# Graph diffusion on one core: the far stalks of two tiles in eight come from a matmul and a block mask instead of a gather

**Profile.** The page is one execution under the profiler, slowest core; times in us unless marked ns, Lnnn a source line. Parts: engine busy times, 40 slices in busy tenths (PEclk is TensorE's granted clock), DMA queues, the critical chain, the costliest instruction groups (busy, mean ns, idle before and its releaser), DMA issues. The chain is left out here.

```text
span 7785.9 us, 190111 instructions
## 1 busy us (share of the span) xinstructions
PE 6560.5 (84%) x42474; PEld 4862.5 (62%) x42475; DVE 5606.4 (72%) x21305; ACT 4284.1 (55%) x12598; POOL 4948.3 (64%) x4940
## 2 busy tenths in 40 slices
PE   8977777777775999999999999997788888888885
PEld 6765565655564777877777777777444444444443
DVE  6777777777776888888888888887555555555555
ACT  0133333333333666666666666654777777777776
POOL 0177777777775666666656666650777777777771
PEclk9978778777777999999999999996898888888887
DMA  4011111111113555555555555574100000010012
GB/s 148 12 37 40 38 38 39 38 38 39 38 38 102 167 167 163 163 162 169 163 162 164 166 165 167 163 161 87 16 14 13 14 14 14 13 14 14 13 14 69
DMA packets 653457, 633.25 MB, mean 81 GB/s; under 512 B 186808, under 2 KB 568351, under 8 KB 653216
## 3 DMA queue, kind: packets, MB, share of 16 engines
q0 software_dynamic: 211328, 358.86, 18.9%
q1 hardware_dynamic: 413664, 246.43, 11.1%
q10 hardware_dynamic: 28224, 25.70, 1.0%
HBM read 540.28 MB, written 90.16 MB: 81 GB/s over the span
## 5 line engine op out<-in xcount | busy, mean ns | idle before, releaser
L799 POOL DMA_INDIRECT attend_kv<-kv_dram,attend_rec x1680 | 1735.9, 1033 | 1157.4 <-PE attend_sum_ps L1082 648.7
L1443 POOL DMA_INDIRECT diffuse_far<-stalks_dram,diffuse_rec x1680 | 1666.7, 992 | 695.8 <-issue 510.1
L591 POOL DMA_INDIRECT records_dram<-sort_rec,sort_row x1564 | 1541.1, 985 | 524.9 <-issue 468.4
L1556 PE MATMUL diffuse_flow_ps<-diffuse_placed,diffuse_dst_hot 128*128 128x392 f32 x3360 | 1638.7, 604 | 232.9 <-DVE diffuse_placed L1519 232.4
L1082 PE MATMUL attend_sum_ps<-attend_kv,attend_hot 128*128 128x272 f32 x3360 | 1129.9, 422 | 109.0 <-DVE attend_kv L932 93.5
L576 ACT ACTIVATE sort_table<-sort_table_ps 128x98 f32<-128x98 f32 x1568 | 399.8, 255 | 1311.4 <-PE sort_table_ps L535 1228.4
L1519 DVE SCALAR_TENSOR_TENSOR diffuse_placed<-all_row,diffuse_of,diffuse_differs 128x392 f32<-128x392 f32 x1680 | 1010.4, 623 | 0.1
L499 PE MATMUL sort_other_ps<-all_ident,sort_src_f 128*128 128x128 f32 x1568 | 580.0, 370 | 456.1 <-DVE sort_junk_r L458 444.9
L953 DVE TENSOR_TENSOR all_sums<-all_sums,attend_sum_ps 128x272 f32 x1680 | 728.4, 434 | 249.0 <-PE attend_sum_ps L1082 240.1
L538 PE MATMUL sort_first_ps<-sort_table,sort_hot_pT 128*128 128x98 f32 x3136 | 866.7, 367 | 0.1
L1556 PEld LDWEIGHTS diffuse_flow_ps<-diffuse_placed,diffuse_dst_hot 128*128 128x128 f32 x3360 | 569.5, 213 | 258.1 <-DVE diffuse_placed L1519 237.6
(11 more groups left out here) (225 smaller groups left out, 14600.9 us busy)
## 6 DMA issues: line engine op xcount, KB each, us to landing
attend_q<-queries_dram SPq DMA_DIRECT2D x1680, 64.0 KB
attend_kv<-kv_dram,attend_rec POOLq DMA_INDIRECT x1680
diffuse_far<-stalks_dram,diffuse_rec POOLq DMA_INDIRECT x1680
records_dram<-count_blank SPq DMA_DIRECT2D x30, 868.0 KB, 18.7
attend_rec<-records_dram SPq DMA_DIRECT2D x210, 124.0 KB
diffuse_rec<-records_dram SPq DMA_DIRECT2D x210, 124.0 KB
records_dram<-sort_rec,sort_row POOLq DMA_INDIRECT x1564
kv_dram<-sort_kv ACTq DMA_DIRECT2D x98, 192.0 KB
```

Of the source, the lines that this page charges most:

```text
L591: nc.gpsimd.indirect_dma_start(rec_dram[:, :], bass.IndirectOffsetOnAxis(ap=row[0:parts, h, j:j + 1], axis=0), rec[0:parts, h, j], None).t ...
L799: nc.gpsimd.indirect_dma_start(kv[:, turn.slot, t, 0:DH + DIM], None, kv_dram[:, :], bass.IndirectOffsetOnAxis(ap=rec[:, turn.slot, t, DST ...
L1443: nc.gpsimd.indirect_dma_start(far[:, turn.slot, t], None, stalks_dram[:, :], bass.IndirectOffsetOnAxis(ap=rec[:, turn.slot, t, DST:DST + ...
L1556: nc.tensor.matmul(flow_ps[:, :, :], dst_hot[:, turn.slot, t], placed[:, t], start=False, stop=False).then_inc(tile_into, 1)
```

**Starting point.**

| | before |
|---|---|
| median of 3 runs | 7781.73 us (7780.46 to 7795.36) |
| profiled execution, time | 7787.61 us |
| profiled execution, span | 7785.9 us |
| PE busy | 6560.5 us (84%) |
| DVE busy | 5606.4 us (72%) |
| ACT busy | 4284.1 us (55%) |
| POOL busy | 4948.3 us (64%) |

**Reference program.**

```python
x_stalk = x @ W_r + b_r                     # 12500 x 4
diff = x_stalk[dst] - x_stalk[src]
out = jnp.zeros_like(x_stalk)
out = out.at[dst].add(diff)
out = out.at[src].add(-diff)
out = out @ W_o + b_o
return jax.nn.gelu(out, approximate=False)
```

**Modification.** In each group the stalks of the first LOOKED = 2 tiles are no longer gathered; GpSimd starts six indirect DMAs for each group instead of eight. For each of the two tiles of the next group TensorE transposes the f32 one-hot of the far node's place (at tile step t = 1), ScalarE copies both transposes to bf16, and TensorE multiplies each by the stalks of all nodes, in three bf16 parts of 392 columns (at t = 6). VectorE then keeps, for each edge, the columns of its own block (two masks of 392 elements, read from PSUM) and sums over the blocks (one reduce of 784 elements into the two tiles' part of `far`). `differs` of the next group waits for that sum as well as for the gathers. The layout of `stalk_parts` has the part ahead of the block, and the near reads take their operand from it with a stride.

```diff
+    LOOKED = 2
-    stalk_parts = k.sb("stalk_parts", [P, NB, 3, STALK], BF16)
+    stalk_parts = k.sb("stalk_parts", [P, 3, NB, STALK], BF16)
+    dstT = k.sb("dstT", [P, LOOKED, P], BF16)
+    chosen = k.sb("chosen", [P, LOOKED, NB, STALK])
+    dstT_ps = k.ps("dstT_ps", [P, 4, P])
+    rows_ps = [k.ps(f"rows_ps{u}", [P, NB, STALK]) for u in range(LOOKED)]
...
             # GpSimd
-                for t in range(G):
+                for t in range(LOOKED, G):
                     nc.gpsimd.indirect_dma_start(far[:, turn.slot, t], None, stalks_dram[:, :],
...
             # ScalarE, step
+                if inside(1):
+                    act.wait_ge(dst_turned, after.g + 1)
+                    need(act, rows_read, LOOKED * after.g)
+                    nc.scalar.activation(dstT[:, :, :], dstT_ps[:, 0:LOOKED], ACT.Copy).then_inc(dst_copied, 1)
...
             # VectorE, step
-                    dve.wait_ge(gathered[turn.slot], 16 * G * turn.used)
+                    dve.wait_ge(gathered[turn.slot], 16 * (G - LOOKED) * turn.used)
+                    dve.wait_ge(far_found, g + 1)
                     nc.vector.tensor_tensor(differs[:, turn.slot], far[:, turn.slot], near[:, :, :], ALU.subtract).then_inc(differ_ready, 1)
...
             # VectorE, at the end of step, after the eight placed tables
+                if inside(1):
+                    need(dve, far_found, after.g)
+                    for u in range(LOOKED):
+                        dve.wait_ge(rows_read, LOOKED * after.g + u + 1)
+                        nc.vector.scalar_tensor_tensor(chosen[:, u], spread(c["row"][:, 0:NB], STALK), of[:, after.slot, u:u + 1],
+                                                       rows_ps[u][:, :, :], ALU.is_equal, ALU.mult).then_inc(row_chosen, 1)
+                    dve.wait_ge(row_chosen, LOOKED * (after.g + 1))
+                    nc.vector.tensor_reduce(far[:, after.slot, 0:LOOKED], chosen[:, :, :, :].rearrange("p u b s -> p u s b"), AX.X, ALU.add).then_inc(far_found, 1)
...
             # TensorE, in the loop over t, right after the table matmul of tile t
+                    if inside(1) and t == 1:
+                        pe.wait_ge(dst_hot_ready, g + 2)
+                        need(pe, dst_copied, g + 1)
+                        for u in range(LOOKED):
+                            last = nc.tensor.transpose(dstT_ps[:, u], dst_hot[:, after.slot, u], c["ident"][:, :])
+                        last.then_inc(dst_turned, 1)
+                    if inside(1) and t == 6:
+                        pe.wait_ge(dst_copied, g + 2)
+                        need(pe, row_chosen, LOOKED * (g + 1))
+                        for u in range(LOOKED):
+                            for n in range(3):
+                                last = nc.tensor.matmul(rows_ps[u][:, :, :], dstT[:, u], stalk_parts[:, n], start=(n == 0), stop=(n == 2))
+                            last.then_inc(rows_read, 1)
...
-                                                    stalk_parts[:, bass.ds(next_blocks[u], 1), :, :].rearrange("p a n s -> p (a n s)"), start=True, stop=True)
+                            last = nc.tensor.matmul(near_parts[:, u], hotT[:, after.slot, u],
+                                                    stalk_parts[:, :, bass.ds(next_blocks[u], 1), :].rearrange("p n a s -> p n (a s)"), start=True, stop=True)
```

More of the change, by code:

```diff
@@ L1409, in diffuse @@
     dst_hot_ready = k.sem("dst_hot_ready")
+    dst_turned = k.sem("dst_turned")
+    dst_copied = k.sem("dst_copied")
+    rows_read = k.sem("rows_read")
+    row_chosen = k.sem("row_chosen")
+    far_found = k.sem("far_found")
     near_ready = k.sem("near_ready")
@@ L1468, in step @@
             def step(turn, inside):
-                then = turn.after(2)
+                after, then = turn.after(1), turn.after(2)
                 if inside(2):
                     one_hots(then)
+                if inside(1):
+                    act.wait_ge(dst_turned, after.g + 1)
+                    need(act, rows_read, LOOKED * after.g)
+                    nc.scalar.activation(dstT[:, :, :], dstT_ps[:, 0:LOOKED], ACT.Copy).then_inc(dst_copied, 1)
+                if inside(2):
                     need(act, near_ready, then.g - 2)
@@ L1476, in step @@
                     nc.scalar.activation(hotT[:, then.slot], hotT_ps[:, :, :], ACT.Copy).then_inc(hot_copied, 1)
-            walk(act, -2, GROUPS - 3, GROUPS, step)
+            walk(act, -2, GROUPS - 2, GROUPS, step)
         @block.vector
@@ L1482, in _ @@
             nc.vector.tensor_copy(ident_bf[:, :], c["ident"][:, :]).then_inc(cleared, 1)
-            nc.vector.tensor_copy(stalk_parts[:, :, 0], stalk[:, :, :]).then_inc(cleared, 1)
+            nc.vector.tensor_copy(stalk_parts[:, 0], stalk[:, :, :]).then_inc(cleared, 1)
             dve.wait_ge(cleared, 3)
-            nc.vector.tensor_tensor(stalk_left[:, :, :], stalk[:, :, :], stalk_parts[:, :, 0], ALU.subtract).then_inc(cleared, 1)
+            nc.vector.tensor_tensor(stalk_left[:, :, :], stalk[:, :, :], stalk_parts[:, 0], ALU.subtract).then_inc(cleared, 1)
             dve.wait_ge(cleared, 4)
-            nc.vector.tensor_copy(stalk_parts[:, :, 1], stalk_left[:, :, :]).then_inc(cleared, 1)
+            nc.vector.tensor_copy(stalk_parts[:, 1], stalk_left[:, :, :]).then_inc(cleared, 1)
             dve.wait_ge(cleared, 5)
-            nc.vector.tensor_tensor(stalk_parts[:, :, 2], stalk_left[:, :, :], stalk_parts[:, :, 1], ALU.subtract).then_inc(cleared, 1)
+            nc.vector.tensor_tensor(stalk_parts[:, 2], stalk_left[:, :, :], stalk_parts[:, 1], ALU.subtract).then_inc(cleared, 1)
             def step(turn, inside):
-                g, then = turn.g, turn.after(2)
+                g, after, then = turn.g, turn.after(1), turn.after(2)
                 if inside(0):
@@ L1564, in step @@
                         for u in (2 * t, 2 * t + 1):
-                            last = nc.tensor.matmul(near_parts[:, u].rearrange("p n s -> p (n s)"), hotT[:, after.slot, u],
-                                                    stalk_parts[:, bass.ds(next_blocks[u], 1), :, :].rearrange("p a n s -> p (a n s)"), start=True, stop=True)
+                            last = nc.tensor.matmul(near_parts[:, u], hotT[:, after.slot, u],
+                                                    stalk_parts[:, :, bass.ds(next_blocks[u], 1), :].rearrange("p n a s -> p n (a s)"), start=True, stop=True)
                         if t == 3:
```

**Predicted.** The prediction took a loop through TensorE and VectorE as the diffusion's bound: 11.6 us plus 0.35 us for the clock, 12.0 us a group, 1.6 us more over 210 groups, about 340 us, giving 8120 us (range 7950 to 8300).

**Outcome.** The kernel now needs 10.0% more time.

| | before | after |
|---|---|---|
| median of the runs | 7781.09 us (7779.73 to 7795.36, 4 runs) | 8582.89 us (8472.33 to 8585.85, 4 runs) |
| ratio to before | | 1.0999, 95% interval 1.0921 to 1.1077 |
| profiled execution, time | 7787.61 us | 8472.33 us |
| the same, mean time of a group (from one difference to the next) | 10.38 us | 13.63 us |

The change made the kernel 10% slower.

The account below looks back on a forecast made before the run.

Parts of the forecast that it names:

- The gathers set the pace before, and no longer do: Diffusion: eight gathers make 10.4 us a group on GpSimd; six need about 7.8 us, so GpSimd stops being the limit.
- A loop of 11.6 us a group at the full clock: Diffusion, TensorE and VectorE: 8.0 us from trace plus estimated transposes, row reads, mask, reduces and semaphores, 11.6 us a group.
- the reduce over 784 elements: VectorE, diffusion: the sum over twice as many elements as the earlier reduce, estimated at about 1.0 us a group.
- the row reads began 8.0 us behind the difference: TensorE: 8.0 us from difference to the seventh table matmul's end, plus 0.4 us for two f32 transposes.
- Six times a quarter of 0.88 us: TensorE row reads: six bf16 matmuls at about a quarter of the f32 pair's 0.88 us, put at 1.2 us.
- 0.35 us a group for the lower clock: TensorE, diffusion: about 1.7 us waiting a group sometimes lowers the clock; 0.35 us added as a mean over groups.

**Why the prediction was wrong, in its size and not in its direction.**

The main cause of the loss is the order of the work: the change closes a loop through TensorE and VectorE, and one pass of this loop takes longer than the gathers that it was to relieve. The next group's rows are read on TensorE behind the seventh table matmul of this group; that matmul hangs on this group's difference; the next difference hangs on the masks and the sum made from the rows. The number that shows it: with the row reads put behind the fourth table matmul instead, and every instruction kept, the kernel took 7775.9 us, 0.9983 of the kernel before (95% interval 0.9973 to 0.9993), where the change as made took 8582.9 us. The lower clock is in part a result of the loop, which leaves TensorE waiting in each pass: with the row reads moved, the diffusion ran at a granted clock (the share of TensorE's full 2.4 GHz) of 0.95 instead of 0.85.

The steps of the prediction, one by one:

- **The gathers set the pace before, and no longer do.** Right. VectorE's difference waited 3.4 us a group for GpSimd's gathers; after the change it waited for none, and GpSimd was idle for want of records.
- **A loop of 11.6 us a group at the full clock.** Right: with TensorE's clock kept up by extra matmuls in its wait and with VectorE's loop over three groups instead of six, the diffusion ran at a granted clock of 1.00, a group took 11.77 us, and the kernel 8087.6 us, 299 us above before (7788.6 us beside it). Two terms in the sum were off and nearly cancelled, which was luck: the reduce over 784 elements took 1.55 us where 1.0 had been put, and the row reads began 8.0 us behind the difference in a group at the full clock, where 8.4 us had been put. (Six times a quarter of 0.88 us is 1.3 us and not the 1.2 us of the sum; the six row reads took 1.16 us.)
- **0.35 us a group for the lower clock.** This is the step that failed: the term was sized far too small. The prediction had seen one group in which, behind a wait of 2.1 us, the second matmul pair took 1.67 us instead of 0.93 us, and took this for a matter of some groups and little time. In the changed kernel's profile five groups in six were slowed, each in two to four of its eight pairs, and the seventh table matmul started 8.94 us behind the difference in the median instead of 7.28 us. With no reloads and no extra matmuls the kernel took 8463.3 us; adding the extra matmuls made it 8087.6 us. So the clock cost 376 us there, 1.8 us a group, and 330 us (8582.9 to 8253.2 us) where the reloads of the next item were still in. The trace of the kernel before had the warning: the seventh table matmul came 7.1 us behind the difference in 116 groups and 8.9 us in the other 93 (medians), while both sorts of group took 10.4 us, since the wait for the gathers hid it. The prediction took its base from a quick group and left out that the new loop has no such wait to hide the slow ones in.
- **Left out, and so put at nothing: VectorE's code.** With three operations a group more (two masks and the sum) and their waits, the code of VectorE's six-fold unrolled loop body was loaded again at each turn: 61 transfers of the instruction queue in 1000 us in the diffusion where the kernel before had none, and two gaps of about 1.5 us in each turn. A loop over three groups instead of six removed the transfers and the gaps. Taking them away saved 166 us (8253.2 to 8087.6 us) with the extra matmuls in place. Without those it saved 120 us by the medians (8582.9 to 8463.3 us), but only 9 us against the changed kernel's profiled execution, since the diffusion's granted clock fell from 0.85 to 0.81 with them; this second price is not firm.

The Trainium skill bears on the last two. In "Runtime: NRT & Kernel Launch", section "Instruction fetch mechanics", the Trainium skill says that an engine's instruction memory is small and that a taken branch to code outside it has to fetch that code before execution goes on; the trace agrees, with the 61 transfers and the gaps beside them. In "TensorE: Matmul & The Clock Gate", section "HAM oscillation", the Trainium skill shows a loop in which a wait in each pass, of 3 to 5 us there, makes each burst of matmuls start at the low clock. The trace agrees in part: here shorter waits of about 2.2 us were enough, with pairs of up to 1.68 us behind them, but in one group of six, behind a wait of 2.1 us, the pairs stayed at 0.93 us or less.

The longer loop alone cost 299 us, and the clock and the reloads together 495 us (8582.9 against 8087.6 us). How the 495 us divide depends on which of the two is taken away first, 376 and 120 us or 330 and 166 us. That such shares add up proves nothing, since they are differences of the same few times; what supports the account is that, with both taken away, every group took 11.7 to 11.9 us, close to the loop's 11.6 us as predicted.

What became of the two gathers saved: with the row reads put behind the fourth table matmul, four groups in six took 9.3 to 9.6 us, below the 10.38 us of before; the two beside the reloads took 11.2 and 12.7 us, and the mean was 10.26 us. Whether the shorter VectorE loop on top of this would make the kernel faster than before stays open: the two together were not run.

**What to carry to other kernels.**

When a resource is relieved, write down the way from the result of one pass of the loop to the start of the next through every engine, in program order, and put a new dependent step as early in each engine's order as its inputs allow: here three places earlier on TensorE were worth 807 us, which brought back the time of before and no more. When such a loop leaves TensorE waiting in each pass, cost it at both clock levels and look in the old trace for slow passes that a wait was hiding. Count what an unrolled loop body gains in instructions, and look at the instruction queue of the stage before and after.

**What the hardware showed that was not expected.**

- Extra matmuls whose results nobody reads, put into TensorE's wait, made the kernel 330 and 376 us quicker, and the granted clock of the diffusion rose from 0.85 to 0.96 and from 0.81 to 1.00.
- Equal waits of TensorE did not lower the clock equally: with VectorE's loop over three groups instead of six, groups of about 12.5 and 14.8 us took turns although TensorE waited 2.1 to 2.4 us in each before its first table matmul.
- Removing the two reload gaps, about 3 us in each turn of six groups, left the mean group unchanged (13.62 and 13.63 us in the profiled executions), while the diffusion's granted clock fell from 0.85 to 0.81: here an idle gap and the clock behind it could not be priced one by one.
- VectorE's reduce of 784 elements took 1.55 us, 2.5 times the 0.62 us of a mask over half as many.
